# The last three token groups finished from their down products instead of through DRAM

**Profile.** One profiled execution on the slowest core, in us unless ns is written; L12 is line 12 of the kernel. 1 busy time (PEld: TensorE's weight loads), 2 busy tenths in 40 slices (PEclk: granted clock), 3 DMA queues, 4 the chain that ended last, 5 costly groups with the idle time before them and its releaser, 6 DMA issues. The chain is left out here.

```text
span 3524.0 us, 57474 instructions
## 1 busy us (share of the span) xinstructions
PE 3232.5 (92%) x17410; PEld 2582.9 (73%) x17410; DVE 2501.6 (71%) x3686; ACT 1951.9 (55%) x3427; POOL 1381.0 (39%) x2129
## 2 busy tenths in 40 slices
PE   8999995899999999999999997859999999999985
PEld 7888884677777777767777775648888888888874
DVE  6777775799999999989999995325555555555453
ACT  2222223778778777778788774214444444444343
POOL 0000000136667676666667666632222222222221
PEclk9999997999999999999999998989999999999997
DMA  6666666455665656565665654247777777777675
GB/s 252 224 225 228 219 232 165 116 155 156 160 163 159 163 153 171 152 167 157 159 164 158 164 153 157 81 120 208 215 214 217 214 211 212 210 215 213 183 273 156
DMA packets 338382, 644.68 MB, mean 183 GB/s; under 512 B 39056, under 2 KB 137936, under 8 KB 333536
## 3 DMA queue, kind: packets, MB, share of 16 engines
q1 hardware_dynamic: 300000, 574.51, 53.1%
q0 software_dynamic: 35840, 50.60, 8.2%
q10 hardware_dynamic: 2304, 16.78, 1.1%
HBM read 422.90 MB, written 219.09 MB: 182 GB/s over the span
## 5 line engine op out<-in xcount | busy, mean ns | idle before, releaser
L874 ACT ACTIVATE sh_plain_room<-att_ps_s,att_neg_max 128x1024 f32<-128x1024 f32 x512 | 570.7, 1116 | 148.4 <-DVE att_neg_max L986 132.9
L986 DVE TENSOR_REDUCE att_neg_max<-att_ps_s 128x1 f32<-128x1024 f32 x512 | 600.8, 1215 | 43.4 <-PE att_ps_s L759 41.8
L759 PE MATMUL att_ps_s<-sh_room 64*128 64x512 f32 x3072 | 431.5, 412 | 71.3 <-ACT sh_plain_room L874 36.7
L1074 POOL DMA_INDIRECT slots<-att_entry,att_slot x384 | 422.1, 1099 | 155.0 <-issue 99.9
L759 PEld LDWEIGHTS att_ps_s<-sh_room 64*128 64x128 f32 x3072 | 288.0, 187 | 175.9 <-issue 142.0
L928 DVE SCALAR_TENSOR_TENSOR sh_plain_room<-sh_plain_room,att_weight 128x1024 f32<-128x1024 f32 x256 | 346.7, 1354 | 9.1
L86 PE MATMUL exp_ps_ab<-sh_room 128*128 128x512 f32 x792 | 323.4, 408 | 17.1 <-DVE sh_plain_room L225 7.4
L1537 POOL DMA_INDIRECT total<-exp_ye,exp_rows x64 | 107.6, 1681 | 552.0 <-ACT exp_ye L1431 433.3
L88 PE MATMUL exp_ps_ab<-sh_room 128*128 128x512 f32 x792 | 312.2, 394 | 0.0
L87 PE MATMUL exp_ps_ab<-sh_room 128*128 128x512 f32 x792 | 311.7, 394 | 0.0
L717 PE MATMUL att_ps_t<-att_ident,sh_plain_room 128*128 128x128 f32 x2048 | 289.7, 279 | 18.2 <-ACT sh_room L818 18.2
(11 more groups left out here) (270 smaller groups left out, 8147.6 us busy)
## 6 DMA issues: line engine op xcount, KB each, us to landing
sh_plain_room<-in_w_t SPq DMA_DIRECT2D x64, 1408.0 KB, 6.3
sh_room<-k_parts SPq DMA_DIRECT2D x260, 256.0 KB, 5.3
sh_room<-v_parts SPq DMA_DIRECT2D x64, 1024.0 KB
sh_room<-q_parts SPq DMA_DIRECT2D x260, 128.0 KB, 4.9
v_parts<-proj_v_out SPq DMA_DIRECT2D x64, 512.0 KB, 3.3
x_parts<-att_x_t SPq DMA_DIRECT2D x64, 512.0 KB, 2.9
sh_plain_room<-in_w_t SPq DMA_DIRECT2D x64, 512.0 KB, 4.3
sh_room<-x_parts SPq DMA_DIRECT2D x15, 2048.0 KB, 12.7
```

Of the source, the lines that this page charges most:

```text
L759: last = nc.tensor.matmul(ps_s[s][:, cols], q_buf[q % 2][rows, q_part, q_cols], k_buf[q % 2][rows, k_part, cols], start=m == 0, stop=m == 2)
L874: nc.scalar.activation(prob[s][i][:], ps_s[s][:], ACT.Exp, bias=neg_max[:, s, i : i + 1], accum_out=total).then_inc(exp_done[s], 1)
L986: nc.vector.tensor_reduce(neg_max[:, s, i : i + 1], ps_s[s][:], AX.X, ALU.max, negate=True).then_inc(max_done[s], 1)
L1074: nc.gpsimd.indirect_dma_start(slots, bass.IndirectOffsetOnAxis(ap=slot[four][:, c : c + 1], axis=0), entry[four][:, c, :], None, bounds_c ...
```

**Timings so far.**

- median of 3 runs: 3533.01 us (3530.25 to 3540.6)
- the profiled execution: 3525.75 us, span 3524.0 us
- busy, of the span: PE 92%, DVE 71%, ACT 55%, POOL 39%
- mean granted TensorE clock: 0.977
- moved by DMA: 644.68 MB

**Task.**

```
x = layernorm(x + attention(x))
z = (silu(xf @ sw1.T) * (xf @ sw3.T)) @ sw2.T      # shared, inner width 704
x = layernorm(x + routed(x) + z)
```

**Modification.** Groups 13 to 15 are no longer added in DRAM. Their rows of `total` (x and the experts' part) are loaded in tiles of 128 tokens, VectorE adds the down product's bank to them, writing straight to a `done` buffer, and takes the statistics of that tile at once; GpSimd works out the factors for the one tile, ScalarE norms it in place and stores 256 KB. The rows are loaded three places ahead in a new order of 16, `ORDER`: five finishes and then group 13, four and then group 14, four and then group 15. `PLACE` gives a group's place, which picks its buffers. Groups 14 and 15 have four finishes beside them instead of five.

```diff
-        FINISH = {g: list(range(5 * q, 5 * q + 5)) for q, g in enumerate(PURE)}
+        FINISH = {PURE[0]: [0, 1, 2, 3, 4], PURE[1]: [5, 6, 7, 8], PURE[2]: [9, 10, 11, 12]}
+        ORDER = FINISH[PURE[0]] + PURE[0:1] + FINISH[PURE[1]] + PURE[1:2] + FINISH[PURE[2]] + PURE[2:3]
+        SUM_STEPS = 3
+        PLACE = {f: k for k, f in enumerate(ORDER)}
+
+        def sent(k):
+            return DMA * sum(TT if f in PURE else 1 for i, f in enumerate(ORDER[0:k]) if i % 2 == k % 2)
+
+        def fin_free(eng, k):
+            f = ORDER[k]
+            if f in PURE:
+                eng.wait_ge(sum_made, SUM_STEPS * TT * (f - PURE[0] + 1))
+            else:
+                eng.wait_ge(fin_normed, f + 1)
...
+            if q:
+                load_rows(sp, g - 1)
             for f in FINISH[g]:
                 load_rows(sp, f)
 
+        def by_tiles(rows, f):
+            rows = rows[f * CHUNK : (f + 1) * CHUNK, :]
+            return rows.rearrange("(t p) d -> p t d", p=P) if f in PURE else rows.rearrange("(p t) d -> p t d", t=TT)
+
         def load_rows(sp, f):
-            if f >= FIN:
-                sp.wait_ge(fin_normed, f - FIN + 1)
-            sp.wait_ge(z_added, DMA * TT * (f + 1))
-            sp.dma_start(fin[f % FIN], total[...].rearrange("(p t) d -> p t d", t=TT)).then_inc(fin_in[f % FIN], DMA)
+            k = PLACE[f]
+            if k >= FIN:
+                fin_free(sp, k - FIN)
+            if f not in PURE:
+                sp.wait_ge(z_added, DMA * TT * (f + 1))
+            sp.dma_start(fin[k % FIN], by_tiles(total, f)).then_inc(fin_in[k % FIN], DMA)
...
                 if u == 0 and q:
-                    act_finish(act, FINISH[g - 1][4])
-                if u >= 2:
+                    for f in FINISH[g - 1][4:]:
+                        act_finish(act, f)
+                    act_sum(act, g - 1)
+                if 2 <= u < 2 + len(FINISH[g]):
                     act_finish(act, FINISH[g][u - 2])
...
+        def act_sum(act, g):
+            k = PLACE[g]
+            for t in range(TT):
+                m = TT * (g - PURE[0]) + t
+                act.wait_ge(sum_ready, m + 1)
+                nc.scalar.activation(done[k % 2][:, t, :], done[k % 2][:, t, :], ACT.Identity, bias=s_shift[:, t : t + 1], scale=s_rstd[:, t : t + 1]).then_inc(sum_normed, 1)
+                act.wait_ge(sum_normed, m + 1)
+                act.dma_start(out[g * CHUNK + t * P : g * CHUNK + (t + 1) * P, :], done[k % 2][:, t, :]).then_inc(fin_out[k % 2], DMA)
...
                 if u == 0 and q:
-                    dve_down(dve, g - 1)
+                    dve_sum(dve, g - 1)
                 sh.dve_hid_low(dve, g, u)
-                if u:
+                if 1 <= u < 1 + len(FINISH[g]):
                     dve_finish(dve, FINISH[g][u - 1])
 
-        def dve_down(dve, g):
+        def dve_sum(dve, g):
+            k = PLACE[g]
+            dve.wait_ge(fin_in[k % FIN], DMA * (k // FIN + 1))
+            dve.wait_ge(fin_out[k % 2], sent(k))
             for t in range(TT):
-                sh.z_copy(dve, g, t, z_banks[t][:])
+                m = TT * (g - PURE[0]) + t
+                dve.wait_ge(sh.z_done, TT * g + t + 1 + TT)
+                nc.vector.tensor_tensor(done[k % 2][:, t, :], z_banks[t][:], fin[k % FIN][:, t, :], ALU.add).then_inc(sum_made, 1)
+                dve.wait_ge(sum_made, SUM_STEPS * m + 1)
+                dve.sem_inc(z_read, 1)
+                if m >= TT:
+                    dve.wait_ge(sum_ready, m - TT + 1)
+                nc.vector.bn_stats(s_stats[:, t, :], done[k % 2][:, t, :]).then_inc(sum_made, 1)
+                dve.wait_ge(sum_made, SUM_STEPS * m + 2)
+                dve.sem_inc(held, 1)
+                nc.vector.bn_aggr(s_mean_var[:, t, :], s_stats[:, t, :]).then_inc(sum_made, 1)
...
-        def pool_down(pool, g):
+        def pool_sum(pool, g):
             for t in range(TT):
-                sh.add_z(pool, g, t)
-                pool.wait_ge(z_added, DMA * (TT * g + t + 1))
-                pool.sem_inc(z_free, 1)
+                m = TT * (g - PURE[0]) + t
+                one = slice(t, t + 1)
+                pool.wait_ge(sum_made, SUM_STEPS * (m + 1))
+                if m >= TT:
+                    pool.wait_ge(sum_normed, m - TT + 1)
+                nc.gpsimd.tensor_tensor(s_var_eps[:, one], s_mean_var[:, t, 1:2], eps_col[:, 0:1], ALU.add).then_inc(sum_step, 1)
+                nc.gpsimd.tensor_tensor(s_neg_mean[:, one], zeros[:, 0:1], s_mean_var[:, t, 0:1], ALU.subtract).then_inc(sum_step, 1)
+                pool.wait_ge(sum_step, 3 * m + 2)
+                nc.gpsimd.tensor_tensor(s_rstd[:, one], s_var_eps[:, one], pow_col[:, 0:1], ALU.pow).then_inc(sum_step, 1)
+                pool.wait_ge(sum_step, 3 * m + 3)
+                nc.gpsimd.tensor_tensor(s_shift[:, one], s_neg_mean[:, one], s_rstd[:, one], ALU.mult).then_inc(sum_ready, 1)
...
-                act_finish(act, FINISH[PURE[-1]][4])
-                act_finish(act, GROUPS - 1)
+                act_sum(act, GROUPS - 1)
...
-                dve_down(dve, GROUPS - 1)
-                dve_finish(dve, GROUPS - 1)
+                dve_sum(dve, GROUPS - 1)
...
-                pool_down(pool, GROUPS - 1)
-                pool_finish(pool, GROUPS - 1)
+                pool_sum(pool, GROUPS - 1)
```

More of the change, by code:

```diff
@@ L1255, in experts @@
         shift = [st.sbuf(f"shift{i}", [P, TT]) for i in range(FIN)]
+        s_stats = st.sbuf("s_stats", [P, TT, 6])
+        s_mean_var = st.sbuf("s_mean_var", [P, TT, 2])
+        s_var_eps = st.sbuf("s_var_eps", [P, TT])
+        s_neg_mean = st.sbuf("s_neg_mean", [P, TT])
+        s_rstd = st.sbuf("s_rstd", [P, TT])
+        s_shift = st.sbuf("s_shift", [P, TT])
         sh.ps_ab = [st.psum(f"ps_ab{i}", [P, 2, CHUNK]) for i in range(2)]
@@ L1276, in experts @@
         fin_step, fin_ready, fin_normed = st.sem("fin_step"), st.sem("fin_ready"), st.sem("fin_normed")
+        sum_made, sum_step, sum_ready, sum_normed = (st.sem(n) for n in ("sum_made", "sum_step", "sum_ready", "sum_normed"))
         fin_in = [st.sem(f"fin_in{i}") for i in range(FIN)]
@@ L1283, in experts @@
         PLAN4 = [["0:", "0;", "1"], ["2", "3", "4"], ["5", "z0", "z1"], ["z2", "z3:", "z3;"]]
-        FINISH = {g: list(range(5 * q, 5 * q + 5)) for q, g in enumerate(PURE)}
+        FINISH = {PURE[0]: [0, 1, 2, 3, 4], PURE[1]: [5, 6, 7, 8], PURE[2]: [9, 10, 11, 12]}
+        ORDER = FINISH[PURE[0]] + PURE[0:1] + FINISH[PURE[1]] + PURE[1:2] + FINISH[PURE[2]] + PURE[2:3]
+        assert sorted(ORDER) == list(range(GROUPS))
+        SUM_STEPS = 3
[8 more added lines that the diff above has]
+                eng.wait_ge(fin_normed, f + 1)
         def of_g(g):
@@ L1340, in sp_pure @@
                 sp.wait_ge(added, DMA * EXPERTS)
+            if q:
+                load_rows(sp, g - 1)
             for f in FINISH[g]:
                 load_rows(sp, f)
+        def by_tiles(rows, f):
+            rows = rows[f * CHUNK : (f + 1) * CHUNK, :]
+            return rows.rearrange("(t p) d -> p t d", p=P) if f in PURE else rows.rearrange("(p t) d -> p t d", t=TT)
         def load_rows(sp, f):
-            if f >= FIN:
-                sp.wait_ge(fin_normed, f - FIN + 1)
-            sp.wait_ge(z_added, DMA * TT * (f + 1))
-            sp.dma_start(fin[f % FIN], total[f * CHUNK : (f + 1) * CHUNK, :].rearrange("(p t) d -> p t d", t=TT)).then_inc(fin_in[f % FIN], DMA)
+            k = PLACE[f]
[4 more added lines that the diff above has]
+            sp.dma_start(fin[k % FIN], by_tiles(total, f)).then_inc(fin_in[k % FIN], DMA)
         def pe_group(pe, g, plan):
@@ L1437, in act_pure @@
                 if u == 0 and q:
-                    act_finish(act, FINISH[g - 1][4])
-                if u >= 2:
+                    for f in FINISH[g - 1][4:]:
+                        act_finish(act, f)
+                    act_sum(act, g - 1)
+                if 2 <= u < 2 + len(FINISH[g]):
                     act_finish(act, FINISH[g][u - 2])
         def act_finish(act, f):
-            i = f % FIN
+            k, i = PLACE[f], f % FIN
             act.wait_ge(fin_ready, f + 1)
-            if f >= 2:
-                act.wait_ge(fin_out[f % 2], DMA * (f // 2))
+            if k >= 2:
+                act.wait_ge(fin_out[k % 2], sent(k))
             for t in range(TT):
-                last = nc.scalar.activation(done[f % 2][:, t, :], fin[i][:, t, :], ACT.Identity, bias=shift[i][:, t : t + 1], scale=rstd[i][:, t : t + 1])
+                last = nc.scalar.activation(done[k % 2][:, t, :], fin[k % FIN][:, t, :], ACT.Identity, bias=shift[i][:, t : t + 1], scale=rstd[i][:, t : t + 1])
             last.then_inc(fin_normed, 1)
             act.wait_ge(fin_normed, f + 1)
-            act.dma_start(out[f * CHUNK : (f + 1) * CHUNK, :].rearrange("(p t) d -> p t d", t=TT), done[f % 2]).then_inc(fin_out[f % 2], DMA)
+            act.dma_start(by_tiles(out, f), done[k % 2]).then_inc(fin_out[k % 2], DMA)
+        def act_sum(act, g):
```

(31 more changed lines are left out.)

**Outcome.** The edit saved 0.76% of the run time.

The changed kernel takes 3506.49 us (median of 4 runs, 3506.22 to 3508.92) where the kernel before takes 3532.67 (4 runs beside it): a ratio of 0.9924 [0.9911, 0.9937], 26.2 us less. A later measurement of both gave medians of 3503.56 against 3529.82 (26.3 less). The last one has single runs only: 3499.18 for the changed kernel, 3525.57 and 3529.16 for the kernel before (26.4 and 30.0 less). The forecast was 3504.1, that is 28.9 less.

The account below looks back on a forecast made before the run. The prediction held that finishing, not the matmuls, sets the pace of groups 14 and 15, before an idle TensorE tail. Gains 19.1 + 3.4 + 6.4 = 28.9 us take the median 3533.01 to 3504.1, range 3500 to 3510 (3496 to 3516 with rivals).

Parts of the forecast that it names:

- Part 1: Tail behind the last down product: 26.5 us shrinks to 7.4, a gain of 19.1.
- Part 2: Group 14: GpSimd no longer waits in group 13's adds; down products start 3.4 us earlier, bounds 0 and 6.9.
- rival B: Tail alone gains, since sums hold VectorE and ScalarE as long as adds held GpSimd; 3514 us, chance 0.15.
- like pair of waits: Kernel before, group 15: TensorE waits twice for VectorE's product, as in group 14 with 2.87 and 2.38 us.
- Part 3: Group 15: first finish no longer held by group 14's adds, so down products gain 6.4 us more.
- 6.8 us less: Group 15: first finish comes 7.4 us after the second SiLU, where before it came 14.2 after.
- The idle stop and its half clock: Before group 15's down products: TensorE still idles some 6 us, then runs the first tile at clock 0.50.
- C: Groups 13 and 14: slower, VectorE blocked in the sum by late rows or buffer; 3544 us were 40 eaten; chance 0.03.
- E: Whole kernel: no visible change, the untouched 3370 us shift by as much as is gained; 3533 us, chance 0.05.
- D: More gain: TensorE's last idle shortens or clock holds, norms hide, fewer DMAs land earlier; 3498 to 3501 us, chance 0.07.

Follow-up runs that it names:

- e6: Changed kernel with group 4's finish moved ahead of ScalarE's cast that waits for group 13's down products; 3502.05 us, ratio 0.9924.
- e1: Kernel before with only group 15 summed from its down products, groups 13 and 14 keeping copy and waited add; 3512.29 us, ratio 0.9951.
- e5: Changed kernel with third store buffer and ScalarE reordered: some finishes moved under down products, group 13's norms split around a unit; 3493.58 us, ratio 0.9901.
- e4: Changed kernel with a third store buffer in the space of the adds' tiles; 3502.38 us, ratio 0.9923.
- e3: Changed kernel plus eight 256 KB adding DMAs of groups 13 and 14, waited for only at the end; 3508.71 us, ratio 0.9927.

**Why the prediction was right, and what was off.**

**Part 1 was right in its sum, and that by luck in two terms.** From the last add to the end it forecast 7.4 us; the three executions have 7.5 to 7.6. From bn_stats to the issue of the store it is 3.20 us (3498.32 to 3501.52), where the earlier trace rows had 4.15. From the landing to the end it is 1.5, where the sum took 0.4 from before: with so short a tail GpSimd's DRAIN ends last, and the prediction has no such term. The two misses, 0.95 and 1.1, nearly cancel. The store itself lands 2.0 us after its issue, where the earlier trace rows gave 2.1. The Trainium skill, "DMA: Bandwidth & Descriptors", section "Anatomy of one DMA — SWDGE (gpsimd) path", has a fit for the GpSimd path that gives an estimated 2.6; this store, from ScalarE's queue, was faster, as the row had it.

**Part 2 was right in its sum.** The down products of 14 start at 91.2 on average against 94.6 in before: 3.4, as forecast. The wait in front of the first sum is 7.65 (forecast 8 to 9), the second SiLU is late behind four norms, and the first finish follows it by 7.5 us (forecast 7.4). One reason was wrong: that GpSimd, ScalarE and VectorE reach the last norm together, with no slack. The last factors were ready 2.6 us before ScalarE took them (2.1 and 2.2 in the other two executions), since finish 4 and three norms stood in its queue; e6 shows that ScalarE decides. The price that rival B put on late rows therefore begins 2.1 to 2.6 us later than the text had it. One reading was wrong too, though no term rests on it: group 15 has no "like pair of waits" in before, but a single one, 2.76 us at 3466.84.

**Part 3 is where the size was off.** It forecast a start of the down products of 15 at 3469.2, that is at 137.1; the three executions have 139.5, 136.1 and 137.1, mean 137.5. The changed kernel thus did what the sum said: first finish of group 15 7.3 us after the second SiLU (forecast 7.4), and 0.4 us taken for a store wait that was 2.45 in one execution and about nothing in two others. What failed is the other end of the subtraction, the "6.8 us less": the 14.2 us from SiLU to first finish in before rest on four adds of together 26.0 us. In the second execution of before the four took 22.2, the 14.2 were 11.4, and the down products of 15 started at 144.0, not 146.9; in e1 the 14.2 were 10.1. Against the execution it was made from, the forecast of 28.9 stands beside 28.6 (191.9 less the mean 163.3); against the mean of both executions of before it is 27.1, and the medians say 26.2 and 26.3. Two executions don't give a distribution; that the slower adds account for the whole 2.6 to 2.7 us between forecast and medians is likely and not shown. Nor is it shown why such adds and stores land now after 5 and now after 10 us.

**The idle stop and its half clock stayed**, as forecast: 7.88, 5.36 and 5.47 us of idling before the down products of 15, and behind each of them the same granted clock of 0.50, the lower level of 1.2 GHz, as in the earlier trace rows. The first window is of the second execution of the changed kernel, the other of e5 (stretch, us, busy us of PE, PEld, DVE, ACT, POOL, clock, DMA share, GB/s):

```profile
3472.80:3475.80 3.00, 3.00 (x7) 2.42 (x8) 0.00 (x0) 2.18 (x4) 0.00 (x0) 0.50 0.29 123
```
```profile
3469.70:3472.70 3.00, 3.00 (x13) 2.50 (x14) 2.81 (x8) 2.04 (x3) 0.07 (x1) 1.00 0.41 162
```

In e5, after 2.77 us, the clock is full, 2.4 GHz, and from the start of the down products to the last add it is 15.7 us instead of 17.8 to 18.6. The prediction named this as 3 us to be had; it needed another order on ScalarE, not this change. The length of a stop does not decide alone, though. In group 14 the clock is 0.50 behind the 2.40 us at 3423.96 in the first execution of the changed kernel, and 1.00 behind a like stop of 2.41 us at 3421.76 in e4; why is not shown:

```profile
3424.00:3426.50 2.50, 2.50 (x6) 2.02 (x7) 2.00 (x4) 2.49 (x4) 0.36 (x2) 0.50 1.01 412
```
```profile
3421.80:3424.80 3.00, 3.00 (x14) 2.49 (x15) 2.50 (x5) 2.98 (x5) 0.38 (x2) 1.00 1.03 404
```

**The rivals.** B is refuted by e1 and the medians (7 us more than the tail). C had no place: while VectorE waited its 7.65 us and ScalarE normed, TensorE went on, with a stop of 0.30 us at 3407.56 and none other from 3381 until 3423.96. E fell to the medians, though a pair of single spans would have shown only 19 of the 26 us. The part of D that said fewer DMAs make landings earlier holds for group 13's small stores (e3), but no time beyond the forecast came of it.

**What to carry to other kernels.**

An engine that computes factors for others should not wait in its own queue for its DMAs: taking those waits away, with all the traffic kept, brought 16.2 us by itself (9 to 21 by the interval). Before a stall is booked as a gain, read it in two executions: the same four transfers took 26.0 us in one and 22.2 in the other. And when the changed part is a small end of a long program, measure it from an event just ahead of it: here the untouched 3340 us varied by more than half of the gain.

**What was not expected of the hardware.**

- Landing times of like transfers differ by a factor of two between executions: the third add of group 14 landed after 9.64 us or after 4.20, and one 1 MB store of the changed kernel took 10.24 us where it took 7.6 and 7.8 in two other executions.
- GpSimd's power on one column takes 0.54 us, on four columns 1.01: four separate tiles take it 2.2.
- GpSimd's DRAIN at the end of the last block takes 4.35 us in the changed kernel, 5.01 in e1 and e3, and 5.34 in before. Where the last store lands early, the span ends 0.2 us behind it (e1, e3 and the changed kernel). What sets its length is not shown.
- The first of group 13's four small stores took ScalarE 1.17 us to issue in one execution and 0.83 in another, where the other three took 0.34.
- The twelve 256 KB stores of the three groups landed after a median of 5.1 us, the last one, alone, after 2.0.
